# Graph-layer gathers released by PE's sums, and a layer's inputs, edges and norm statistics in one block

## What was changed

The gathers of the plain layers now wait for one semaphore only: pair n starts once PE has summed pair n-4. The gathers of the attention scores wait for PE's expanded rows of pair n-2, where they waited for DVE's product of pair n-5. The block between two layers is gone: its work is done at the head of the edges' block, each engine passing from one to the other by itself. The statistics are sums: DVE's scaling of `agg` accumulates the sum of each chunk, ACT squares each chunk about a centre (the mean of the first chunk) and accumulates, and a few small operations give mean and variance; `bn_stats` is gone. The clearing of `agg` on POOL goes by chunks, each after its update. The last norm becomes a part of `gate_inputs`, chunk by chunk ahead of the tiles that need it.

```diff
 ACC = NP + P
 LAG = 4
-WINDOW = 5
+WINDOW = 4
+SCORE_WINDOW = 2
 LAYERS = 5
 XROW = D + 2
 PARTS = 3
@@ -503,9 +504,9 @@
                         pool.wait_ge(scored, it * 2 - 1 + q)
                         pool.wait_ge(kept[q], it * 16)
                 if not first:
-                    pool.wait_ge(multiplied, it * PAIRS + u - WINDOW + 1 + RING)
-                elif u >= WINDOW:
-                    pool.wait_ge(multiplied, u - WINDOW + 1 + RING)
+                    pool.wait_ge(expanded, it * PAIRS + u - SCORE_WINDOW + 1)
+                elif u >= SCORE_WINDOW:
+                    pool.wait_ge(expanded, u - SCORE_WINDOW + 1)
                 pool.sem_inc(begun, 1)
                 for j in (2 * u, 2 * u + 1):
                     nc.gpsimd.indirect_dma_start(
...
-def gate_inputs(k, ffn, src, src_bias):
+def gate_inputs(k, ffn, src, src_bias, norm=None):
...
-        lp = bank("lp")
+        banks = k.gl.banks if norm else [bank(f"b{i}") for i in range(TA + TB + 1)]
+        ta, tb, lp = banks[0:TA], banks[TA:TA + TB], banks[TA + TB]
+        TILES = CHUNK // P
...
@@ -1055,6 +1056,8 @@
                 if src_bias:
                     pe.wait_ge(shifted, K * (t // STEP) + K)
+                if norm:
+                    pe.wait_ge(k.gl.updated, K * (t // TILES) + K)
                 if t >= TA:
                     pe.wait_ge(added, t - TA + 1)
                 for b in range(K):
@@ -1112,8 +1115,14 @@
                 act.wait_ge(weights, loads)
                 for i in range(3):
                     shift(i)
+            if norm:
+                norm.squares(act)
+                for n in range(4):
+                    norm.scale(act, n)
             spread(0)
             for t in range(NT):
+                if norm and t % TILES == 0 and t // TILES + 4 < len(CHUNKS):
+                    norm.scale(act, t // TILES + 4)
                 if src_bias and t % STEP == 0 and STEP <= t < (NSTEP - 2) * STEP:
                     shift(t // STEP + 2)
                 act.wait_ge(flipped, t + 1)
@@ -1129,6 +1138,8 @@
             def add_tile(t):
+                if norm and t % TILES == 0:
+                    norm.update(dve, t // TILES)
                 dve.wait_ge(turned, t + 1)
                 v.tensor_tensor(k.x[:, t, :], k.x[:, t, :], ta[t % TA][:, 0:D], ALU.add).then_inc(added, 1)
@@ -1168,6 +1179,9 @@
                     dve.wait_ge(flipped, t - 2 * STEP + 1)
                 normalise(k, xn[:, i % 2, t % STEP, :], t).then_inc(xn_ready, 1)
+            if norm:
+                norm.moments(dve, lambda: None)
+                norm.slope(dve, k.gl.cols)
             for t in range(AHEAD - 1):
                 add_tile(t)
                 if t > 0:
@@ -1720,7 +1734,8 @@
 def mixture(k, ffn, src, src_bias):
-    gate_inputs(k, ffn, src, src_bias)
+    if src_bias:
+        gate_inputs(k, ffn, src, src_bias)
     route(k, ffn)
     experts(k, ffn)
@@ -1915,7 +1930,192 @@
                 bias_tile(t)
...
-def graph_layer_edges(k, l, tag):
+class LayerNorm:
+    def __init__(self, k, l):
+        self.k, self.l = k, l
+        self.parts = [(i, min(CHUNK, N - i)) for i in range(0, N, CHUNK)]
+    def moments(self, dve, between):
+        k, g, v = self.k, self.k.gl, self.k.nc.vector
+        s, whole = g.scale, g.whole
+        def multiply(n, b):
+            at, width = CHUNKS[n]
+            inside = self.parts[n][1]
+            part = k.agg[:, b, at:at + inside]
+            v.scalar_tensor_tensor(out=part, in0=part, scalar=1.0, in1=k.dinv_row[:, at:at + inside], op0=ALU.mult,
+                                   op1=ALU.mult, accum_out=g.sums[:, b, n:n + 1]).then_inc(g.conv, 1)
+            if inside < width:
+                rest = k.agg[:, b, at + inside:at + width]
+                v.tensor_tensor(rest, rest, k.dinv_row[:, at + inside:at + width], ALU.mult).then_inc(g.multiplied, 1)
+        for b in range(K):
+            multiply(0, b)
+        dve.wait_ge(g.conv, K)
+        v.tensor_scalar(g.centre[:], g.sums[:, :, 0], -1.0 / CHUNK, None, ALU.mult).then_inc(g.centred, 1)
+        for n in range(1, len(CHUNKS)):
+            for b in range(K):
+                multiply(n, b)
+        dve.wait_ge(g.multiplied, K)
+        dve.wait_ge(g.conv, K * len(CHUNKS))
+        v.tensor_reduce(whole[:, 0, :], g.sums[:], AX, ALU.add).then_inc(g.folded, 1)
+        between()
+        dve.wait_ge(g.folded, 1)
+        v.tensor_scalar(g.mv[:, :, 0], whole[:, 0, :], 1.0 / N, None, ALU.mult).then_inc(g.folded, 1)
+        dve.wait_ge(g.folded, 2)
+        v.tensor_tensor(s[:, 1, :], g.mv[:, :, 0], g.centre[:], ALU.add).then_inc(g.folded, 1)
+        dve.wait_ge(g.folded, 3)
+        v.tensor_tensor(s[:, 1, :], s[:, 1, :], s[:, 1, :], ALU.mult).then_inc(g.folded, 1)
+        dve.wait_ge(g.squared, K * len(CHUNKS))
+        v.tensor_reduce(whole[:, 1, :], g.squares[:], AX, ALU.add).then_inc(g.folded, 1)
+        dve.wait_ge(g.folded, 5)
+        v.scalar_tensor_tensor(out=g.mv[:, :, 1], in0=whole[:, 1, :], scalar=1.0 / N, in1=s[:, 1, :], op0=ALU.mult,
+                               op1=ALU.subtract).then_inc(g.folded, 1)
+        dve.wait_ge(g.folded, 6)
+        v.tensor_scalar(g.mv[:, :, 1], g.mv[:, :, 1], 0.0, None, ALU.max).then_inc(g.stat, 1)
+    def slope(self, dve, cols):
+        g, v = self.k.gl, self.k.nc.vector
+        s = g.scale
+        dve.wait_ge(g.root, 1)
+        v.reciprocal(s[:, 0, :], s[:, 0, :]).then_inc(g.step, 1)
+        dve.wait_ge(g.step, 1)
+        v.tensor_tensor(s[:, 0, :], s[:, 0, :], cols[:, 2 * K:3 * K], ALU.mult).then_inc(g.step, 1)
+        dve.wait_ge(g.step, 2)
+        v.tensor_tensor(s[:, 1, :], s[:, 0, :], g.mv[:, :, 0], ALU.mult).then_inc(g.step, 1)
+        dve.wait_ge(g.step, 3)
+        v.tensor_tensor(s[:, 1, :], cols[:, 3 * K:4 * K], s[:, 1, :], ALU.subtract).then_inc(g.step, 1)
+    def update(self, dve, n):
+        k, g = self.k, self.k.gl
+        at, width = CHUNKS[n]
+        for b in range(K):
+            dve.wait_ge(g.scaled, n * K + b + 1)
+            k.nc.vector.scalar_tensor_tensor(
+                out=k.h[:, b, at:at + width], in0=k.agg[:, b, at:at + width], scalar=k.floor[:, bass.ds(self.l, 1)],
+                in1=k.h[:, b, at:at + width], op0=ALU.max, op1=ALU.add).then_inc(g.updated, 1)
+    def squares(self, act):
+        k, g, nc = self.k, self.k.gl, self.k.nc
+        s = g.scale
+        act.wait_ge(g.centred, 1)
+        for n, (at, width) in enumerate(self.parts):
+            for b in range(K):
+                i = n * K + b
+                act.wait_ge(g.conv, i + 1)
+                if i:
+                    act.wait_ge(g.squared, i)
+                nc.scalar.activation(g.away_sq[:, 0:width], k.agg[:, b, at:at + width], ACT.Square,
+                                     bias=g.centre[:, b:b + 1], accum_out=g.squares[:, b, n:n + 1]
+                                     ).then_inc(g.squared, 1)
+        act.wait_ge(g.stat, 1)
+        nc.scalar.activation(s[:, 0, :], g.mv[:, :, 1], ACT.Sqrt, bias=k.eps[:, 0:1]).then_inc(g.root, 1)
+        act.wait_ge(g.step, 4)
+        act.wait_ge(g.multiplied, K)
+    def scale(self, act, n):
+        k, g = self.k, self.k.gl
+        at, width = CHUNKS[n]
+        for b in range(K):
+            k.nc.scalar.activation(k.agg[:, b, at:at + width], k.agg[:, b, at:at + width], ACT.Identity,
+                                   bias=g.scale[:, 1, b:b + 1], scale=g.scale[:, 0, b:b + 1]).then_inc(g.scaled, 1)
+class NextInputs(LayerNorm):
+    def sync(self, sp):
+        k, l, a, g = self.k, self.l, self.k.a, self.k.gl
...
+        load_first_half_tiles(k, sp)
+        for i in range(NSTEP):
+            sp.wait_ge(g.biased, STEP * (i + 1))
+            sp.dma_start(tile_rows(k.xl_table, i * STEP, STEP, 0, D), g.rows[:, i % 2, :, :]).then_inc(g.stored[i % 2], 16)
+        sp.wait_ge(g.weights, 80)
+        sp.wait_ge(g.swept, 1)
+    def vector(self, dve):
+        k, l, g, v = self.k, self.l, self.k.gl, self.k.nc.vector
+        row, tb = g.rows, g.banks[0:4]
+        TILES = CHUNK // P
+        def add_biases():
+            dve.wait_ge(g.weights, 80)
+            v.tensor_tensor(g.rowb[:], g.bias[:, 0:D], g.bias[:, D:2 * D], ALU.add).then_inc(g.summed_bias, 1)
+            v.tensor_tensor(g.rootb[:], g.cols[:, 0:K], g.cols[:, K:2 * K], ALU.add).then_inc(g.summed_bias, 1)
+        self.moments(dve, add_biases)
+        self.slope(dve, g.cols_before)
+        dve.wait_ge(g.summed_bias, 2)
+        def bias_tile(t):
+            i = t // STEP
+            if t % STEP == 0 and i >= 2:
+                dve.wait_ge(g.stored[i % 2], 16 * (i // 2))
+            dve.wait_ge(g.xl_ready, t + 1)
+            v.tensor_tensor(row[:, i % 2, t % STEP, :], tb[t % 4][:, 0:D], g.rowb[:], ALU.add).then_inc(g.biased, 1)
+        t = 0
+        for n in range(len(CHUNKS)):
+            self.update(dve, n)
+            while n >= 1 and t < n * TILES:
+                bias_tile(t)
+                t += 1
+        while t < NT:
```

(149 more changed lines are left out.)

14 lines of the change are left out of this document (10 added, 4 removed).

## What the kernel has to compute

```python
# scores of the attention layer
alpha = einsum(h_src, a_src) + einsum(h_dst, a_dst) + sum(relu(edge_attr @ edge_W.T + edge_b) * h_dst)

# five plain layers
h = input_feature
for l in range(L):                       # L = 5
    xl = h @ W[l] + b[l]
    ee = edge_attr @ We[l] + be[l]
    msg = norm * relu(xl[row] + ee)
    agg = zeros_like(xl).at[col].add(msg)
    conv = agg + relu(xl + root[l]) / deg[:, None]
    mean = conv.mean(axis=0)
    var = conv.var(axis=0)
    hbn = (conv - mean) * rsqrt(var + BN_EPS) * gamma[l] + beta[l]
    if l < L - 1:
        hbn = relu(hbn)
    h = hbn + h
# then x = x + h, a layer norm of each row, and the last expert layer, whose gate is x @ gate_w + gate_b
```

## Baseline

| | |
|---|---|
| Time, median of 3 runs | 6056.12 us (6053.9 to 6076.91) |
| The profiled execution | 6070.75 us, span 6069.0 us |
| PE busy | 4321.2 us (71% of the span) |
| DVE busy | 3000.5 us (49%) |
| POOL busy | 2953.9 us (49%) |
| ACT busy | 2162.7 us (36%) |
| Granted TensorE clock, mean | 0.838 of full speed |
| Gathers of the plain layers, L1959 on POOL, x2080 | 1974.6 us busy, 949 ns each |
| Gathers of the attention scores, L511 on POOL, x416 | 400.6 us busy, 963 ns each |

### Its profile

The page is one execution under the profiler, slowest core; times in us unless marked ns, Lnnn a source line. Parts: engine busy times, 40 slices in busy tenths (PEclk is TensorE's granted clock), DMA queues, the critical chain, the costliest instruction groups (busy, mean ns, idle before and its releaser), DMA issues. The chain is left out here.

```text
span 6069.0 us, 97065 instructions
## 1 busy us (share of the span) xinstructions
PE 4321.2 (71%) x21956; PEld 3597.1 (59%) x21957; DVE 3000.5 (49%) x7137; ACT 2162.7 (36%) x4764; POOL 2953.9 (49%) x3174
## 2 busy tenths in 40 slices
PE   5667745869996767767677677776777757777678
PEld 4444434758885666656666566665666656666555
DVE  4444456662223554455545545545455555445644
ACT  2111115622222444434444344443444434444311
POOL 3545435823333555535555355553555535555233
PEclk8887877979998888878888788887888878888689
DMA  5555545735654444434444344443444434444332
GB/s 188 170 171 169 166 127 165 206 108 162 179 179 133 116 120 114 115 100 119 120 115 116 98 114 118 118 114 99 114 118 121 115 99 120 114 120 117 112 104 87
DMA packets 429338, 782.78 MB, mean 129 GB/s; under 512 B 212572, under 2 KB 269520, under 8 KB 412007
## 3 DMA queue, kind: packets, MB, share of 16 engines
q0 software_dynamic: 136704, 360.53, 22.1%
q1 hardware_dynamic: 281489, 402.18, 21.1%
q10 hardware_dynamic: 11094, 19.50, 1.1%
HBM read 669.16 MB, written 114.48 MB: 129 GB/s over the span
## 5 line engine op out<-in xcount | busy, mean ns | idle before, releaser
L1959 POOL DMA_INDIRECT g_g<-xl_table,g_idx x2080 | 1974.6, 949 | 1586.4 <-DVE g_onehot L2086 635.1
L2006 PE MATMUL g_b<-g_onehot,g_msg 128*128 128x128 f32 x8320 | 1384.0, 321 | 776.6 <-ACT g_msg L2065 491.8
L2006 PEld LDWEIGHTS g_b<-g_onehot,g_msg 128*128 128x128 f32 x8320 | 1312.8, 231 | 972.8 <-DVE agg L2094 755.3
L1993 PE MATMUL g_b<-g_we,g_ea 128*128 128x256 f32 x4160 | 1297.8, 442 | 273.4 <-DVE g_msg L2081 162.3
L2094 DVE TENSOR_TENSOR agg<-agg,g_b 128x256 f32 x2080 | 869.4, 418 | 1214.3 <-remote 706.2
L1993 PEld LDWEIGHTS g_b<-g_we,g_ea 128*128 128x128 f32 x4160 | 846.1, 226 | 406.9 <-DVE g_msg L2081 192.1
L2065 ACT ACTIVATE g_msg<-g_msg 128x512 f32<-128x512 f32 x1040 | 650.2, 625 | 1070.3 <-DVE g_msg L2081 881.5
L2081 DVE TENSOR_TENSOR g_msg<-g_g,g_b 128x512 f32<-128x512 f32 x1040 | 712.3, 685 | 567.9 <-PE g_b L1993 203.7
L543 PE MATMUL sc_pe_h<-ae_h_rows,sc_onehot 128*128 x1664 | 494.6, 448 | 243.6 <-DVE sc_prod L648 238.2
L511 POOL DMA_INDIRECT sc_g<-h_table,sc_idx x416 | 400.6, 963 | 390.7 <-DVE sc_prod L648 273.8
L543 PEld LDWEIGHTS sc_pe_h<-ae_h_rows,sc_onehot 128*128 128x128 f32 x1664 | 343.2, 217 | 351.0 <-issue 293.8
(11 more groups left out here) (306 smaller groups left out, 3694.0 us busy)
## 6 DMA issues: line engine op xcount, KB each, us to landing
g_ea<-in_ea SPq DMA_DIRECT2D x260, 512.0 KB
ex_w<-in_f_w SPq DMA_DIRECT2D x80, 1024.0 KB
e_rows<-sc_g SPq DMA_DIRECT2D x52, 1088.0 KB
at_g<-e_rows SPq DMA_DIRECT2D x104, 544.0 KB, 4.5
g_g<-xl_table,g_idx POOLq DMA_INDIRECT x2080
xl_table<-g_rows SPq DMA_DIRECT2D x25, 640.0 KB, 3.8
sc_rel<-rel_row ACTq DMA_DIRECT2D x52, 256.0 KB
sc_g<-h_table,sc_idx POOLq DMA_INDIRECT x416
```

Source lines behind the costliest of these rows:

```text
L1959: nc.gpsimd.indirect_dma_start(out=g.g[:, j, :], out_offset=None, in_=k.xl_table[:, :], in_offset=bass.IndirectOffsetOnAxis(ap=g.idx[:, q, ...
L1993: last = nc.tensor.matmul(ep[u % EB][:, i * D:(i + 1) * D], g.ea[:, q, (at + i) * P:(at + i + 1) * P], g.we[:], start=True, stop=True)
L2006: last = nc.tensor.matmul(ps[u % (SB // 2)][:, at:at + P], g.msg[:, j, b * P:(b + 1) * P], g.onehot[:, j, :], start=True, stop=True)
```

## Forecast, written ahead of the run

The prediction took POOL's gathers as the floor of the plain layers, with stalls above it. Savings of 130 us there, 20 between layers and 14 in the last norm summed to 164, giving 5892 us, range 5700 to 6040.

## Timing with the edit

Change in run time: -7.5%.

The changed kernel takes 5604.56 us (median, 5599.01 to 5610.75) against 6055.01 us for the kernel before on the same chip: a ratio of 0.9249, with a 95% interval of 0.9225 to 0.9273. The profiled execution has a span of 5603.7 us where the one before had 6069.0 us.

The account below looks back on a forecast made before the run.

Parts of the forecast that it names:

- POOL's 20.0 us a body as a floor: Plain layers: 16 gathers occupy POOL 20.0 of a body's 25.15 us, so at most 670 us can come back.
- The gathers' traffic holds up the other engines: Plain layers: gathers' traffic stalls other engines while POOL runs ahead; DVE stood still 5.09 us in the body read.
- POOL now stops one or two pairs earlier: Plain layers: POOL stops four pairs ahead of PE's sums, one or two pairs (2.5 us each) earlier, so stalls shrink.
- A fifth of the stall comes back: Plain layers: if the stall shrinks by a fifth, 1 us returns in each of 130 bodies, 130 us.
- The scores left at nothing: Attention scores: the changed wait of their gathers was counted as no gain.
- 3 us of statistics and 2 us of the block's end: Between layers: squares on ACT save 3 us, POOL's idling at the block's end 2 us; four times 5 is 20 us.
- The last norm gives 14 us: Last norm: cheaper statistics, scaling moved beside the gate's tiles and no block end save about 14 of PE's 33.9 us wait.
- The strongest way to the other side: Plain layers: waiting for each pair's own landing adds 0.8 us in 130 bodies, giving 6126 us; chance of slower 0.10.

## Afterwards

### Why the prediction had the right sign and missed the size

The forecast was 5892 us with a range of 5700 to 6040, and the kernel took 5604.56 us: the direction was right, the gain nearly three times as large as forecast (450 against 164 us).

**Main cause.** A gather of the plain layers is now released by PE's own signal in place of DVE's, and so are the gathers of the scores. With only the first of these waits exchanged the kernel took 5772 us (edge stages 3564 to 3271 us), with only the second 5904 us (score stage 789 to 636 us): 287 and 154 us, 441 of the 450 us. That in the plain layers it is the engine that gives the signal, and not how far ahead POOL may run, is shown by changing the distance alone: with DVE's signal at 3, 5 and 7 pairs the edge stages took 3497, 3564 and 3644 us, with PE's (in the kernel with the joined blocks) at 3, 4 and 7 pairs 3422, 3266 and 3291 us. At 7 pairs the two differ by 353 us. Nor is it the lead that POOL really had: a pair's gathers started 3.8 pairs ahead of DVE's finished additions in the kernel before and again 3.8 pairs ahead with PE's sums at 7 pairs, and the edge stages took 3564 and 3291 us. For the scores the engine and the distance were not taken apart.

**How it works in the plain layers, as far as the traces show.** POOL's 2080 gathers take 2600 us at 1.25 us each, most of the 3564 us, and the rest is POOL standing still. Call it a stop where the starts of two gathers lie 1.5 us or more apart, and a run what lies between two stops. Pair for pair the new wait is the stricter one: PE sums pair n-4 only after ACT's relu of it, and that waits for DVE's addition of pair n-4, so PE's signal can't come before the addition of pair n-5 that the kernel before waited for. It wins by how the stops fall. While POOL issues gathers one after another, PE's signals are rare (0.2 per us), and they come in a bunch 1.2 to 2.0 us after POOL's last gather (4 per us), in the kernel before and in the changed one. In the kernel before, a gather started 0.82 us after DVE's addition of pair n-5 in the median, and POOL went on pair by pair: 229 of its 510 runs are of two gathers, that is one pair. After a run of four gathers or more it stood still for 3.15 us in the median (from the last gather's end), after a shorter one for 0.78 us. In the changed kernel a gather started 0.63 us after PE's signal in the median; only 33 of 342 runs are of two gathers and 111 are of eight, and after a run of four or more POOL stood still for 2.22 us. So POOL stopped 510 times before and 342 times after, for some 1.9 us each in the mean both times, and its longest wait within a layer fell from 5.8 to 2.8 us. ACT's wait for PE's node tile (one product a body for the nodes' own term) fell from 868 us to 132 us: the median from that product's record end to its signal went from 6.34 to 1.69 us. The stops, the runs and the waits are counted, and the link to the release is tested by the distances; that DVE comes forward one pair at a time because PE's signals are missing again as soon as POOL has started is read from the order of the programs and the timeline, and is argued.

**In the scores** the picture is another: POOL stopped more often and not less (76 times against 61, in one trace each), its longest run fell from 16 gathers to 9 and its longest stop from 8.0 to 4.7 us, and what it stood still beyond the 1.25 us of a gather fell from 267 to 113 us.

**Step by step:**

- *POOL's 20.0 us a body as a floor, so that 5.15 us a body, 670 us, is all that can come back.* The floor held: a body takes 25.1 us in the mean, 27.4 before. But the one body that was read, 25.15 us, was no mean: the mean room was 7.4 us a body, 964 us in all.
- *The gathers' traffic holds up the other engines.* Not borne out. With gathers of half the bytes, but as many rows, the kernel took 6102 us, and ACT waited 873 us for PE's node tile as against 868. The observation behind it, that DVE came back just after POOL's run had ended, was right; it is POOL's issuing, at 0.95 us a gather whatever the length of a row, that goes with it.
- *POOL now stops one or two pairs earlier, and a shorter way ahead makes the stall shrink.* POOL's lead over DVE's additions did fall, by more than forecast (from 3.8 to 1.2 pairs), but that isn't what helped in the plain layers: with PE's sums at 7 pairs the lead was 3.8 again and the kernel took 5628 us. Runs grew from 4.1 to 6.1 gathers in the mean. A smaller distance to PE's sums, 3 in place of 4, made the kernel 160 us slower. Only with DVE's signal did a smaller distance help: 3 in place of 5 gave 67 us of the edge stages.
- *A fifth of the stall comes back, 1 us in each of 130 bodies (130 us).* The term was mis-sized: 298 us, or 2.3 us in each body. There was no row behind the fifth.
- *The scores left at nothing.* This failed too, without a reason given: 151 us came back there, about as much as the miss on the plain layers. POOL's waits for DVE's product, 273.8 us with single ones of up to 8.3 us, stood in the list of waits, and the wait was changed there in the same way; POOL's waits are 128.8 us now. That stops grew shorter as POOL stopped earlier is what the forecast had in mind for the plain layers, and it is in the scores that the traces fit it.
- *3 us of statistics and 2 us of the block's end, four times (20 us).* Measured: 5.3 us. The squares were priced at 9.4 us for 14 as if ACT ran them without a break; each takes 0.91 us with the reading of the accumulator and the wait for the one before, 11.9 us from the first square to the reduction behind the last, so 1.67 us was saved a layer. The end of the block gave 0.9 us and not 2, and the way from the last addition to the first product with `dinv_row` became longer, 2.23 us in place of 1.41.
- *The last norm gives 14 us.* Measured: 2.8 us. PE's wait of 33.9 us was no reserve; it was the time of DVE's and ACT's norm, and is 32.7 us now. DVE has 9.1 us of updates, 10.4 of additions, 10.5 of statistics and 9.6 of normalising to do in either order, and the update of a chunk now stands in the midst of them.
- *The strongest way to the other side, waiting for a gather's own landing at 0.8 us a body,* was a real cost with too little weight for this window: DVE waits 590.8 us for landings in the changed kernel, and with the distance cut to 3 pairs 1277.1 us, which can be part of the 160 us there.

**What stays open.** Whether PE's work was finished when its records say so. The record of a matmul's end is modelled, as the Trainium skill says too ("Perfetto Trace Analysis", section "Summary: the profiler window per engine type": for TensorE the end is an estimate). The bunches speak for finished work whose signal is late, without proving it: the product of pair 4 was signalled 0.05 us after the node tile, though its own records take 1.03 us. Why a signal of PE and POOL's issuing should get in each other's way isn't shown by any run here, nor what lets one through: in the kernel before no signal of a node tile fell inside a run of gathers, and with a memset of POOL put in twice in each body 86 of 104 did, 0.11 us after the record's end in the median. These pauses cost more than they gave, 6419 us; the memset also slowed DVE and eight gathers in a row followed it. TensorE's granted clock was higher in the changed plain layers (0.91 against 0.83 of full speed), and no run holds it still, but it doesn't order the results: the changed kernel with PE's sums at 3 pairs had a mean clock of 0.883 and took 5765 us, at 7 pairs 0.873 and 5628 us.

### What to carry to other kernels

When an engine that runs ahead waits for a signal, count how its stops fall, and not only how long they are in total: many runs of a single pair are a sign that it is released piece by piece. Then try the signal of another engine, even of one that comes later in the chain: PE's sums follow DVE's additions pair for pair, and still released POOL in fewer and fuller runs. Try the distance anew afterwards: 3 pairs cost 160 us, while 4 and 7 were nearly level. Before leaving a stage at nothing, sum what the engine with the most work waits for in it: POOL's waits ahead of the gathers of both stages fell by 405 us of this result's 450. A mean over the stage, not one loop body, gives the room.

### What the runs showed of the hardware that was not expected

While POOL issues indirect gathers back to back, PE's signals come at 0.2 per us, and 1.2 to 2.0 us after the run's end at 4 per us (1.7 with the sums at 3 pairs); a node tile's signal came 6.34 us after its record's modelled end at the median, and 0.11 us where POOL had paused before it. Halving the row length left POOL's time for a gather at 947 ns. A POOL memset of 1.80 us stretched a DVE operation of 0.34 us beside it to 1.86 us (1.82 us in the median of 229). TensorE's mean granted clock was higher with the shorter stalls, up from 0.83 to 0.91 of full speed in the plain layers, between its levels of 1.2 and 2.4 GHz.
